# Norms on ScalarE in the feed-forward layers, and the sums of the answers spread over four frames in the middle attention

**Profile.** The page is one execution under the profiler, slowest core; times in us unless marked ns, Lnnn a source line. Parts: engine busy times, 40 slices in busy tenths (PEclk is TensorE's granted clock), DMA queues, the critical chain, the costliest instruction groups (busy, mean ns, idle before and its releaser), DMA issues.

```text
span 1292.3 us, 25355 instructions
## 1 busy us (share of the span) xinstructions
PE 1021.6 (79%) x7834; PEld 731.3 (57%) x7834; DVE 824.0 (64%) x2020; ACT 559.6 (43%) x2140; POOL 602.6 (47%) x762
## 2 busy tenths in 40 slices
PE   2799999998638773499999986999999988288760
PEld 1577666676426662355555654666676666266550
DVE  4788888886414341377777766888988875234334
ACT  0455565556312220155555551655555665132210
POOL 1434555553426777332333303245655553437772
PEclk9899999999959997599999997999999999689995
DMA  8122222110023330100000001122331110133324
GB/s 255 50 91 76 87 86 80 56 59 19 20 53 97 101 95 12 52 31 17 18 17 1 2 2 65 54 76 90 105 104 50 48 36 18 35 85 96 93 59 162
DMA packets 86239, 82.53 MB, mean 64 GB/s; under 512 B 15951, under 2 KB 66792, under 8 KB 86112
## 3 DMA queue, kind: packets, MB, share of 16 engines
q1 hardware_dynamic: 69376, 60.61, 15.4%
q0 software_dynamic: 10240, 17.35, 4.0%
q10 hardware_dynamic: 6496, 2.95, 0.9%
HBM read 39.22 MB, written 24.91 MB: 50 GB/s over the span
## 4 chain that ended last, share of the span: by engine, by line
PE 57%; DVE 12%; issue 9%; SPq 6%; POOL 6%; DMA 5%; ACT 3%; POOLq 2%; DVEq 0%; ACTq 0%
PE ps L813 10%; PE ps L768 7%; PE ps L830 7%; PE ps L700 6%; PE ps L795 6%; PE ps L734 4%; SPq L654 3%; PE ps L722 3%; SPq L648 3%; POOL answers L1623 3%; PE ps L760 3%; ACT prob L1359 2%; PE ps L841 2%; DVE shift L1080 2%; PE ps L907 2%
## 5 line engine op out<-in xcount | busy, mean ns | idle before, releaser
L1359 ACT ACTIVATE prob<-ps,shift 128x128 f32<-128x128 f32 (+1 forms) x768 | 311.8, 421 | 116.6 <-DVE shift L1080 115.5
L1623 POOL DMA_INDIRECT answers<-yraw,qT x192 | 187.8, 978 | 111.4 <-DVE yraw L1295 59.5
L1080 DVE TENSOR_REDUCE shift<-ps 128x4 f32<-128x512 f32 (+1 forms) x192 | 182.6, 951 | 50.5 <-PE ps L768 24.1
L813 PE MATMUL ps<-tb,prob 128*128 128x128 f32 x1152 | 169.5, 283 | 0.1
L1085 DVE COPY pT<-ps 128x512 f32<-128x512 f32 x192 | 131.7, 686 | 46.2 <-PE ps L813 46.0
L1359 ACT ACTIVATION_READ_ACCUMULATOR prob<-ps,shift 128x1 f32 x768 | 158.5, 206 | 0.0
L813 PEld LDWEIGHTS ps<-tb,prob 128*128 128x128 f32 x1152 | 122.1, 141 | 63.6 <-issue 59.8
L1573 POOL DMA_INDIRECT routed<-row_out,row_at x128 | 129.1, 1009 | 24.3 <-issue 21.1
L830 PE MATMUL ps<-pT,v 128*64 128x256 f32 x768 | 111.1, 395 | 11.5 <-issue 8.8
L768 PE MATMUL ps<-keyT,qT 64*128 64x256 f32 (+1 forms) x1024 | 119.4, 352 | 0.0
L1386 ACT ACTIVATE yraw<-ps 128x256 f32<-128x256 f32 x128 | 49.1, 383 | 151.4 <-PE ps L830 151.4
(11 more groups left out here) (155 smaller groups left out, 1774.2 us busy)
## 6 DMA issues: line engine op xcount, KB each, us to landing
swapped<-rot_b SPq DMA_DIRECT2D x160, 128.0 KB, 2.1
qT<-routed SPq DMA_DIRECT2D x192, 68.0 KB
shared<-in_w_up SPq DMA_DIRECT2D x32, 256.0 KB
shared<-in_w_down SPq DMA_DIRECT2D x32, 128.0 KB
swapped<-answers SPq DMA_DIRECT2D x8, 512.0 KB, 3.6
shared<-answers SPq DMA_DIRECT2D x8, 512.0 KB, 6.8
answers<-yraw,qT POOLq DMA_INDIRECT x192, 2.2
routed<-nothing ACTq DMA_DIRECT2D x1, 2244.0 KB, 10.3
```

Of the source, the lines that this page charges most:

```text
L813: last = pe.transpose(ps[:, BANK_SIDE + bank, h * P:(h + 1) * P], prob[:, s % 4, h, c * P:(c + 1) * P], ident)
L1080: dve.tensor_reduce(shift[:, lt % 2, 4 * g:4 * g + 4], score_view(L, s, lt), AX.X, ALU.max, negate=True)\
L1359: last = act.activation(prob[:, s % 4, h, 0:keys(lt)], score_view(L, s, lt)[:, h, :], ACT.Exp, bias=shift[:, lt % 2, one:one + 1], accum_o ...
L1623: pool.indirect_dma_start(answers, bass.IndirectOffsetOnAxis(rows_in[:, g % XSLOTS, b, R_ID:R_ID + 1].bitcast(U32), 0), ey[:, g % YSLOTS, ...
```

**Old kernel.**

| what | value |
|---|---|
| median of 3 runs | 1302.37 us (1300.74 to 1305.19) |
| profiled execution, first to last instruction | 1292.3 us |
| mean granted TensorE clock in it | 0.928 |
| busy PE / DVE / ACT / POOL | 1021.6 / 824.0 / 559.6 / 602.6 us |
| feed-forward attention, 100 to 300 us: busy PE / DVE / ACT | 189.87 / 170.97 / 116.84 us of 200 |
| middle attention, 570 to 780 us: busy PE / DVE / ACT | 187.49 / 151.19 / 119.28 us of 210 |
| last feed-forward attention, 810 to 1000 us: busy PE / DVE / ACT | 181.38 / 162.71 / 110.01 us of 190 |

**Computes.**

```python
x = x + 0.5 * ffn(layernorm(x))      # first
x = x + attn(layernorm(x))           # middle: 16 heads, causal, with a null key and value
x = x + 0.5 * ffn(layernorm(x))      # last, same weights

def ffn(x):                          # x is the normalised input
    h = rmsnorm(x, attn_norm_w)
    q, k, v = heads(h @ qkv_w + qkv_b)          # 16 query heads, 4 key heads of 64, rotary
    x = x + attention(q, k, v, window=128, sink) @ proj_w + proj_b
    h2 = rmsnorm(x, ffn_norm_w)
    topv, topi = top_k(h2 @ gate_w + gate_b, 4) # of 32 experts
    return x + sum(softmax(topv) * expert_topi(h2))
```

**Patch.** In the feed-forward layers ScalarE takes the norm over: it subtracts the mean into a new tile (centre), and scales that once to xn and once to hh, for each of the two tiles of a batch. VectorE makes the negated mean that it needs. The tiles go into two neighbouring frames, between the exponentials and the second copy of the probabilities, and the statistics, the moments and the root move one frame earlier, the base of the residual one frame later. In the middle layer the four sums of a batch go into the four frames that end with the one of its statistics, one in each; two of batch 1 stand ahead of the frames.

```diff
--- before.py
+++ after.py
@@ -157,7 +157,7 @@
 
 
 ATTENTION_SIGNALS = dict(
-    stats=(2, 2), moments=(2, 2), pow_ready=(2, 1), rstd=(1, 1), xn_ready=(2, 0), normed=(2, 2), xT_ready=(1, 1),
+    stats=(2, 2), moments=(2, 2), pow_ready=(2, 1), rstd=(1, 1), xn_ready=(2, 0), normed=(2, 2), centred=(2, 0), xT_ready=(1, 1),
     misc_full=(28, 11), rot_ready=(0, 4), sine_ready=(5, 0), cosine_ready=(5, 0), swapped0=(40, 0), swapped1=(40, 0), swapped2=(40, 0), swapped3=(40, 0),
     q_ready=(4, 1), kT_ready=(0, 1), k_ready=(1, 4),
     v_ready=(2, 2), null_ready=(0, 2), scores_full=(8, 8), shift_ready=(8, 8), exp_done=(8, 8),
@@ -359,6 +359,8 @@
         mv = sb("mv", [P, 2, 2])
         powers = sb("powers", [P, 2, 2])
         rstd = sb("rstd", [P, 2, 2])
+        neg_mean = sb("neg_mean", [P, 2])
+        centre = sb("centre", [P, 2, D])
         minus_half = sb("minus_half", [P, 4])
         eps = sb("eps", [P, 1])
         xn = sb("xn", [P, 2, D])
@@ -521,6 +523,12 @@
                 yield from ahead_at(L.plan[f], before)
             elif (f - slot) % 8 == 0 and 1 < (f - slot) // 8 + 1 < BATCH:
                 yield (f - slot) // 8 + 1, (f - slot) // 8 % 2 ^ 1
+
+        def due(f, slot):
+
+            rounds, left = divmod(f - slot, 8)
+            if left == 0 and 0 < rounds + 1 < BATCH:
+                yield rounds + 1
 
         def block_of(i):
 
@@ -994,6 +1002,10 @@
                     for t in range(2):
                         dve.bn_aggr(mv[:, t, :], stat[:, t, :]).then_inc(S["moments"], 1)
                     dve.wait_ge(*S.at("moments", 2 * b + 2))
+                    if L.ffn:
+                        if later(b):
+                            dve.wait_ge(*S.at("normed", 2 * b))
+                        dve.tensor_scalar(neg_mean[:, :], mv[:, :, 0], -1.0, None, ALU.mult)
                     dve.tensor_scalar(powers[:, 0, :], mv[:, :, 1], EPS, None, ALU.add).then_inc(S["pow_ready"], 1)
                     if L.ffn:
                         dve.tensor_scalar(powers[:, 1, :], mv[:, :, 1], 1.0 + EPS, EPS * EPS, ALU.mult, ALU.add)\
@@ -1003,17 +1015,10 @@
                     dve.wait_ge(*S.at("rstd", b + 1))
                     if later(b):
                         dve.wait_ge(*S.at("xT_ready", b))
-                        if L.ffn:
-                            dve.wait_ge(*S.at("base_ready", b))
                     for t in range(2):
                         xt = xr[:, b * T + t * P:b * T + t * P + P]
                         dve.tensor_scalar(xn[:, t, :], xt, mv[:, t, 0:1], rstd[:, 0, t:t + 1], ALU.subtract,
-                                          ALU.mult).then_inc(S["xn_ready" if L.ffn else "normed"], 1)
-                    if L.ffn:
-                        for t in range(2):
-                            xt = xr[:, b * T + t * P:b * T + t * P + P]
-                            dve.tensor_scalar(hh[:, t, :], xt, mv[:, t, 0:1], rstd[:, 1, t:t + 1], ALU.subtract,
-                                              ALU.mult).then_inc(S["normed"], 1)
+                                          ALU.mult).then_inc(S["normed"], 1)
 
                 def rotated(b, i, misc, to, angle, ready):
 
@@ -1169,31 +1174,37 @@
                             dve.wait_ge(*S.at(f"sent{lt}", 64 * k))
                         dve.tensor_copy(row_at[:, lt, :], place[:, :]).then_inc(S["place_step"], 1)
 
-                def combine(b, par):
-
-                    dve.wait_ge(*S.at(f"fetched{par}", 16 * (b // 2 + 1)))
-                    for n in range(TOPK):
-                        if n:
-                            dve.wait_ge(*S.at("combined", 4 * b + n))
-                        xt = xr[:, b * T:(b + 1) * T].rearrange("p (t d) -> p t d", t=2)
-                        dve.tensor_tensor(xt, answer[:, par, :, n * D:(n + 1) * D], xt, ALU.add)\
-                            .then_inc(S["combined"], 1)
-                    dve.wait_ge(*S.at("combined", 4 * b + 4))
-                    dve.sem_inc(S["settled"], 1)
+                def combine(b, n):
+
+                    par = b % 2
+                    if n:
+                        dve.wait_ge(*S.at("combined", 4 * b + n))
+                    else:
+                        dve.wait_ge(*S.at(f"fetched{par}", 16 * (b // 2 + 1)))
+                    xt = xr[:, b * T:(b + 1) * T].rearrange("p (t d) -> p t d", t=2)
+                    dve.tensor_tensor(xt, answer[:, par, :, n * D:(n + 1) * D], xt, ALU.add)\
+                        .then_inc(S["combined"], 1)
+                    if n == TOPK - 1:
+                        dve.wait_ge(*S.at("combined", 4 * b + 4))
+                        dve.sem_inc(S["settled"], 1)
 
                 if not L.ffn:
                     dve.memset(vz[:, :, :, :, :].rearrange("p s c h w -> p (s c h w)"), 0.0).then_inc(S["vz_zero"], 1)
-                    combine(0, 0)
+                    for n in range(TOPK):
+                        combine(0, n)
                 statistics(0)
                 dve.wait_ge(*S.at("stats", 2))
                 moments(0)
-                norm(0)
+                if not L.ffn:
+                    norm(0)
                 first_front(L, front_step)
                 if L.ffn:
                     statistics(1)
                     dve.wait_ge(*S.at("stats", 4))
                     moments(1)
-                    norm(1)
+                else:
+                    combine(1, 0)
+                    combine(1, 1)
                 if L is layers[0]:
                     dve.wait_ge(loaded_third, 16 * LOADS[2])
                     dve.wait_ge(loaded_second, 16 * LOADS[1])
@@ -1212,19 +1223,22 @@
                             cosines(b, i, use)
                         for kk, lt in at_slot(frame, (4, 8, 12, 16)):
                             sink_shift(kk, lt)
-                        for b, par in norms_at(L, f, -4, 2):
+                        for b, par in norms_at(L, f, -5, 2):
                             moments(b)
                         if frame.unit(L.lag):
                             k, s = frame.unit(L.lag)
                             copy_pT(k, s)
                         take(L, frame.steps[1:], front_step, tail_step)
-                        for b, par in norms_at(L, f, -3, 2):
-                            norm(b)
+                        if not L.ffn:
+                            for b, par in ahead_at(frame, 2):
+                                norm(b)
                         for kk, lt in at_slot(frame, (5, 9, 13, 17)):
                             normaliser(kk, lt)
-                        for b, par in norms_at(L, f, -5, 1):
-                            if not L.ffn:
-                                combine(b, par)
+                        if not L.ffn:
+                            for n in range(TOPK):
+                                for b in due(f, n - 2):
+                                    combine(b, n)
+                        for b, par in norms_at(L, f, -6, 1):
                             statistics(b)
                             dve.wait_ge(*S.at("stats", 2 * b + 2))
                 body()
@@ -1342,8 +1356,26 @@
                     act.activation(row_out[:, lt, :, 0:D], x1[:, :].unsqueeze(1).broadcast_to([P, TOPK, D]), ACT.Copy,
                                    scale=rms[:, 0:1]).then_inc(S["h2_ready"], 1)
 
+                def norm(b, t):
+
+                    if t == 0:
+                        act.wait_ge(*S.at("rstd", b + 1))
+                        if later(b):
+                            act.wait_ge(*S.at("base_ready", b))
+                    xt = xr[:, b * T + t * P:b * T + t * P + P]
+                    act.activation(centre[:, t, :], xt, ACT.Identity, bias=neg_mean[:, t:t + 1])\
+                        .then_inc(S["centred"], 1)
+                    act.wait_ge(*S.at("centred", 2 * b + t + 1))
+                    act.activation(xn[:, t, :], centre[:, t, :], ACT.Copy, scale=rstd[:, 0, t:t + 1])\
+                        .then_inc(S["xn_ready"], 1)
+                    act.activation(hh[:, t, :], centre[:, t, :], ACT.Copy, scale=rstd[:, 1, t:t + 1])\
+                        .then_inc(S["normed"], 1)
+
                 def front_step(b, par, misc, use, kind, i):
                     if kind == "turn_x":
+                        if L.ffn and b < 2:
+                            norm(b, 0)
+                            norm(b, 1)
                         act.wait_ge(*S.at("misc_full", use + 1))
                         if L.ffn:
                             act.activation(xT[:, :], misc[:, 0:T], ACT.Copy, scale=col[:, C_W1:C_W1 + 1])\
@@ -1408,7 +1440,7 @@
                 first_front(L, front_step)
 
                 def body():
-                    for frame in L.plan:
+                    for f, frame in enumerate(L.plan):
                         take(L, frame.steps[0:1], front_step, tail_step)
                         if frame.unit(L.lag + 1):
                             k, s = frame.unit(L.lag + 1)
@@ -1423,6 +1455,10 @@
                             exps(k, s)
```

(8 more changed lines are left out.)

**Predicted.** It took a loop of VectorE's row maximum, ScalarE's exponentials, the probabilities' copy and TensorE's weighing to bound feed-forward attention. Feed-forward batches -6, middle layer -1, layer starts +1.5 gave about -5.5 us: 1297 us, range 1284 to 1306.

**Outcome.** The edit cost 0.76% of the run time.

The changed kernel takes 1312.31 us (1308.24 to 1313.38) against 1301.55 us before (a fourth run beside the three of the table above): the ratio is 1.0076, with a 95% interval of 1.0053 to 1.0098. The change made the kernel slower by 0.8%, where a gain of 0.4% was forecast. The profiled execution spans 1306.4 us, that of before 1292.3.

A forecast was written before the change was run, and what follows sets the result against it.

The forecast's parts named there:

- 0.2 more because the moments leave the frame before: Feed-forward attention: moving the moments one frame earlier gains a further 0.2 us per batch, over six batches in two layers.
- Those 1.89 us vanish: Feed-forward attention: ScalarE's 1.89 us idle, once in eight frames, disappears when xn and hh leave VectorE.
- 0.3 us back per batch: Feed-forward attention: gain of 0.3 us per batch counted for moving the norm from VectorE to ScalarE.
- About 0.8 us: Feed-forward attention: three partly overlapped ScalarE passes ahead of the second copy cost about 0.8 us, both frames 1.6 us.
- The rival that priced each half at 1.3 us: Feed-forward norm: each half costs ScalarE 1.3 us, twelve batches lose 0.5 us each, 1309 us; slower in all had 0.19.
- 0.5 to 1 us: Start of each feed-forward layer: the serial ScalarE norm costs about 0.5 to 1 us, 1.5 us in two layers.
- At most 0.2 us a batch: Middle attention: spreading the four sums gains at most 0.2 us per batch, 1 us in seven.

**Why the prediction was wrong.**

**The main cause.** The kernel got slower because statistics, moments and root of the feed-forward norm moved one frame earlier, which let GpSimd's rotary adds of 1.26 to 1.28 us run while VectorE came to small operations on SBUF, and these waited until the add had ended. With the three moves undone (the old frames), and all else of the change kept, the kernel took 1293.46 us instead of 1312.31. With the three moves kept, and GpSimd's adds put behind a wait that keeps them clear of VectorE's operations, it took 1294.47 us. In between, the time follows how much VectorE's operations were lengthened in a batch, whichever they were (durations in one steady batch of the first layer, less the 0.17 us, for xr 0.29, that they take unhindered). The batch is one in which TensorE kept its higher clock:

| kernel, norm on ScalarE in all | lengthened | by, us | batch, us | time, us |
|---|---|---|---|---|
| old frames | none | 0 | 38.67 | 1293.46 |
| early frames, adds behind VectorE's value add | none | 0 | 38.66 | 1294.47 |
| early frames, adds behind VectorE's copy pT | xr, denom | 2.1 | 39.63 | 1306.22 |
| the whole change | idxf, sink_diff, denom | 3.2 | 40.43 | 1312.31 |
| early statistics and moments, old root | sshift, denom | 3.4 | 40.63 | 1314.69 |

The clock takes a part of the last column. At the same mean granted clock, 0.926, one execution of the whole change took 1308.24 us and two with the old frames 1293.01 and 1293.27: some 15 of the 18.9 us between the medians. The other executions of the whole change had 0.915 to 0.919.

The Trainium skill's page GPSIMD Engine Reference, under Specifications, says that GpSimd shares its SBUF interfaces with VectorE, with contention for VectorE instructions in a 2-port performance mode or with two SBUF inputs. The traces agree for sink_diff, denom and xr, which have two SBUF inputs, and for a row maximum from PSUM, which kept its 1.22 us under an add. idxf, sshift and xn have one SBUF input and were held, RECIPROCAL has one and was not (0.25 us at 559.20 in before, under an add); in which mode they ran no run here shows.

**The step that failed: "0.2 more because the moments leave the frame before".** The prediction counted the moved moments as a gain of 0.2 us a batch on VectorE and never asked what GpSimd would do. GpSimd had waited 1.46 us for the moments, at the head of its list, and that idle wait kept its next add behind VectorE's small operations. Taking it out of that place cost about 1.75 us a batch: 38.67 us with the old frames, 40.43 with the early ones.

**"Those 1.89 us vanish", and "0.3 us back per batch".** The idle of ScalarE ahead of its exponentials came from xn, which took 2.43 us on VectorE. Most of that was no work: the same two passes took 0.60 us in the middle layer. In before the second of them ended with an add of GpSimd too. The prediction took the held time for the price of the passes and did not see that the adds could find another operation: VectorE's busy time in a batch stayed at 33.4 us in the whole change, and fell to 30.4 with the old frames. Even there nothing came back: a steady batch took 38.67 us, against 38.59 with the norm on VectorE, because the three ScalarE passes stood ahead of ScalarE's second copy of the turned probabilities, for which TensorE's weighing of the values waits (1.59 us, in before 0.50). With the passes behind that copy the batch took 37.94 us, 0.65 less. So the gain was there to be had, and the place of the passes lost it.

**"About 0.8 us" for three passes on ScalarE.** It was 1.04 us: 0.39 to 0.41 us a pass, not 0.31, and partly overlapped. The Trainium skill's page ScalarE: Activation LUTs, under Rules for kernel authors, gives about 0.3 us per ACTIVATE and 0.83 ns per element, so an estimate of 0.41 us for 128 elements; the trace agrees for these passes. The prediction's row was a square, which took 0.31 us. The rival that priced each half at 1.3 us had the sign right, but for another reason than the one measured.

**"0.5 to 1 us" at each layer's start.** With the norm on ScalarE, in the old frames, the first transpose of the last layer waited 5.12 us instead of 4.10, so the serial norm did cost 1.0 us there. But the second norm cost another 1.0 us, and the two batches after it 1.3 and 1.2 us: some 4.5 us in the last layer and 3.5 in the first, instead of 0.75. That is most of the 10.3 us between the kernel with only the middle layer's sums spread (1283.14) and that with the norm on ScalarE in the old frames (1293.46). That these two batches lose because less was to be won there (in before xn's second pass took 0.68 and 1.02 us in them, and 2.18 later) is argued, not shown. With the passes behind the copy the kernel took 1286.06 us; most of that gain is the 0.73 us in each steady batch.

**"At most 0.2 us a batch" in the middle layer.** It was 1.38 us: 28.68 us a batch before, 27.30 after. The prediction set a row maximum beside scores that TensorE wrote for the next one; the trace of after shows a row maximum beginning at 615.21 while those scores run to 616.40. So the four sums did stand on the path: three of 0.44 us went, and TensorE's wait fell from 1.89 to 0.51 us. With the sums spread and the feed-forward layers as before, the kernel took 1283.14 us, 17.7 us less than before.

Between the profiled executions it is 10.8 us. The middle layer is 12.5 us shorter there (from its first transpose to that of the last layer 246.4 us before, 233.9 with this part alone): 8.3 from six batches at 1.38, 0.8 from the layer's start, and 3.4 because before was granted the lower clock for 3.4 us at 664.89 and again at 695.61, which made three of its batches 29.6 to 30.0 us long, while none of these batches had it with this part alone. The other layers lost 1.6. The remaining 7 us lie between the profiled execution of before (span 1292.3 us) and its median, and go with the granted clock: of the 17 executions of before measured beside this one, the nine under 1301 us had 0.925 to 0.929 and the six above 1303 us 0.921, and the four with this part alone had 0.926 to 0.932. Whether the four sums' place changed the clock no run here shows.

**The sum.** By the medians: the middle part -17.7 us, the norm on ScalarE +10.3, the earlier frames +18.9, together +11.5; measured +10.8 against the runs of before beside it. The forecast, twelve batches at 0.3 and 0.2 us, had -1 for the middle part, -3.6 and +1.5 for the norm, and -2.4 for the earlier frames.

**What to carry to other kernels.**

An operation on VectorE that is short by its shape and long in the trace may be held by GpSimd: lay the two timelines side by side and compare the ends, before its time is counted as work that moving it would save. A wait of an engine off the critical path can be what keeps two engines apart, so ask of every removed or earlier wait which instructions will start sooner and what they will overlap. And pair a row maximum with its own scores by the order of the frame, not by the nearest end in the timeline.

**What the runs showed of the hardware.**

Several of VectorE's operations on SBUF (idxf, sink_diff, sshift, xr, xn, denom) waited until GpSimd's elementwise add had ended, up to 1.3 us for one add and 2.16 us through a root and an add in a row, while GpSimd's add kept its 1.26 to 1.28 us. Others did not wait. In before, two BATCH_NORM_AGGREGATE took their usual 0.25 us at 33.23, inside an add that ran from 32.79 to 34.05, and the operation on powers at 33.52, inside the same add, took 0.56 us instead of 0.15.

An indirect DMA that GpSimd issued held some operations and not others. In before, sink_diff took 0.16 us at 149.04 under an issue that ran from 148.74 to 149.79. But row_at, a CAST of 4 elements a partition, took 0.36 us instead of 0.17 at 352.19 and ended with the issue (351.62 to 352.58), and xn's second pass at 133.35 stood through the rest of an issue and the add behind it. What decides between them no run here shows.

TensorE's granted clock fell to its lower level for 3.4 us in some batches of after, behind waits of 1.39 and 1.89 us within 6 us (eight weighing products 1.79 us instead of 1.08), and stayed at the higher one in others with the same two waits; such a batch took 41.13 us instead of 40.43. What decides between them no run here shows.
